# Graph attention on one core: layer-norm shifts on GpSimd, score maxima read from PSUM, one transpose for the score rows, another order in graph 0

## What was changed

The shift of a layer norm is made on GpSimd, in two operations behind the power, and VectorE's operation goes. The maximum is read from PSUM, without a copy and without a diagonal matrix. One transpose of a tile that holds s1 by columns and the maxima gives both the rows of s1 (64 partitions of 128) and the rows for the maximum; it stands behind the third head, where before the rows of s1 came from a product of their own behind the first. The copy that spread the node sum goes. The two factors are two exponentials from one tile of exponents.

In graph 0 TensorE first makes 26 products with the unit matrix, VectorE applies the norm to half of the tiles, maxima and values come ahead of the spread scores (`scores_on_all`), which are made for one head instead of two, GpSimd makes three tiles of head 0, and VectorE copies the first half of the mask.

```diff
-    POOL_FIRST = [0, 3] + [3, 2] * (H // 2 - 1)
+    POOL_FIRST = [3, 3] + [3, 2] * (H // 2 - 1)
...
-            def inverse_roots(half, done):
-                pool.tensor_tensor(rs[:, half, :], var[:, half, :], minus_half[:, :], ALU.pow).then_inc(done, 1)
+            def inverse_roots(n, half, roots, negated, done):
+                pool.tensor_tensor(rs[:, half, :], var[:, half, :], minus_half[:, :], ALU.pow).then_inc(roots, 1)
+                pool.wait_ge(roots, n + 1)
+                pool.tensor_scalar(nrs[:, half, :], rs[:, half, :], -1.0, None, ALU.mult).then_inc(negated, 1)
+                pool.wait_ge(negated, n + 1)
+                pool.tensor_tensor(shift[:, half, :], mv[:, half, :, 0], nrs[:, half, :], ALU.mult).then_inc(done, 1)
...
+            gen(0, 0, 0)
             gen(0, 0, 1)
...
+            for _ in range(WARM):
+                nc.tensor.matmul(acc_flat[1][:, 0:P], ident[:, :], ident[:, :], start=True, stop=True)
...
+            def score_rows(n):
+                pe.wait_ge(s1_kept, n + 1)
                 pe.wait_ge(tmax_done, n + 1)
+                settle(pe)
+                nc.tensor.transpose(rows_ps[0:H * T + H, :], s1n[:, :], ident[:, :]).then_inc(sT_ps, 1)
...
+            def largest(n):
                 pe.wait_ge(wsum_done, n + 1)
+                pe.wait_ge(smax_done, n + 1)
+                settle(pe)
+                nc.tensor.matmul(fps[:, 0:H], smax[top, 0:1].broadcast_to([H, P]), ident[top, top],
+                                 start=True, stop=True).then_inc(m_ps, 1)
...
             scores(0)
+            score_rows(0)
+            largest(0)
+            pe.wait_ge(expo_step, 2)
+            pe.wait_ge(sT_done, 1)
+            node_values(0, 0, T // 2)
+            node_values(0, T // 2, T)
             scores_on_all(0)
-            maxima_by_row(0, fps[:, BANK:])
-            scores_by_row(0, acc_flat[1])
-            largest(0, fps[:, BANK:])
-            node_values(0, 0, T // 2)
-            pe.wait_ge(m_done, 1)
-            node_values(0, T // 2, T)
             mask_transpose(0, 0)
-            pe.wait_ge(sT_done, 1)
-            scores_on_all(1)
...
                     head(b, p, h)
-                    if front and h == 0:
-                        scores_by_row(b + 1, fps)
...
                         if h == 2:
-                            maxima_by_row(b + 1, fps)
+                            score_rows(b + 1)
...
-            def h_rep(n):
-                act.wait_ge(hT_done, n + 1)
-                nc.scalar.activation(hsum_rep[:, :], hsum[:, :].broadcast_to([P, P]), ACT.Copy).then_inc(hrep_done, 1)
...
-                nc.scalar.activation(sT[:, :], ps[0:H, :], ACT.Copy).then_inc(sT_done, 1)
+                nc.scalar.activation(sT[:, :], rows_ps[0:H * T, :], ACT.Copy).then_inc(sT_done, 1)
...
-                nc.scalar.activation(factor[p], expo[:, 0:2, :, :], ACT.Exp).then_inc(exp_done, 1)
+                for c in range(2):
+                    nc.scalar.activation(factor[p][:, c, :, :], expo[:, 0, :, :], ACT.Exp,
+                                         scale=SLOPE if c else 1.0).then_inc(exp_done, 1)
...
                     if front and h == 1:
-                        step = lambda: (rows_out(b + 1, fps), mask_out(b + 1, 1 - p, 0) if post else None)
+                        step = lambda: mask_out(b + 1, 1 - p, 0) if post else None
...
+                    if front and h == 3:
+                        step = lambda: rows_out(b + 1)
+                        at = 4
...
-            def shifts(n, half, roots, done):
-                dve.wait_ge(roots, n + 1)
-                v.scalar_tensor_tensor(shift[:, half, :], mv[:, half, :, 0], -1.0, rs[:, half, :], ALU.mult,
-                                       ALU.mult).then_inc(done, 1)
+            def unit_in_rest():
+                dve.wait_ge(ln_shift, 1)
+                for t in range(R, T):
+                    v.tensor_scalar(xn[:, t, :], x_ln[:, t, :], rs[:, 0, t:t + 1], shift[:, 0, t:t + 1], ALU.mult,
+                                    ALU.add).then_inc(ln_rest, 1)
+            def first_mask_half():
+                dve.wait_ge(mask_ps, 1)
+                v.tensor_scalar(mask[0][:, 0:R, :].rearrange("p r w -> p (r w)"), mps_flat, float(2 ** PACK_SHIFT), None,
+                                ALU.mult).then_inc(mask_done, 1)
...
-            def max_diagonal(n):
-                dve.wait_ge(smax_done, n + 1)
-                v.tensor_scalar(smax_diag[:, :], ident[0:H, 0:H], smax[:, 0:1], None, ALU.mult).then_inc(diag_done, 1)
-            def keep_max(n, ps=fps):
+            def shift_scores(n):
                 dve.wait_ge(m_ps, n + 1)
-                v.tensor_copy(m_bc[:, :], ps[:, 0:H]).then_inc(m_done, 1)
-                m = m_bc[:, :].rearrange("p (a h) -> p a h", a=1).broadcast_to([P, T, H])
+                m = fps[:, 0:H].rearrange("p (a h) -> p a h", a=1).broadcast_to([P, T, H])
```

More of the change, by code:

```diff
@@ L48, in gat_block @@
     PACK_SHIFT = 5
-    CONSTS = 10
+    CONSTS = 9
     LAST_ORDER = [1, 0]
+    WARM = 26
     RHO_CAP = 100.0
@@ L107, in gat_block @@
         ident = sb("ident", [P, P], F32)
-        ones = sb("ones", [H, P], F32)
         minus_half = sb("minus_half", [P, T], F32)
@@ L113, in gat_block @@
         w_s = sb("w_s", [P, 2 * H], F32)
-        w_rep = sb("w_rep", [P, 2, P], F32)
+        w_rep = sb("w_rep", [P, 1, P], F32)
         edge = sb("edge", [P, H], F32)
@@ L124, in gat_block @@
         rs = sb("rs", [P, 2, T], F32)
+        nrs = sb("nrs", [P, 2, T], F32)
         shift = sb("shift", [P, 2, T], F32)
@@ L128, in gat_block @@
         hsum = sb("hsum", [P, 1], F32)
-        hsum_rep = sb("hsum_rep", [P, P], F32)
-        sn = sb("sn", [P, T, 2 * H], F32)
+        s1n = sb("s1n", [P, H * T + H], F32)
+        s2n = sb("s2n", [P, T, H], F32)
         thr = [sb(f"thr{p}", [P, T, H], F32) for p in range(2)]
@@ L133, in gat_block @@
         wsum = [sb(f"wsum{p}", [P, H, V], F32) for p in range(2)]
[L134 to L139, removed]
+        sT = sb("sT", [H * T, P], F32)
+        smax = sb("smax", [H * T + H, 1], F32)
+        expo = sb("expo", [P, 2, T, H], F32)
         rho = [sb(f"rho{p}", [P, T, H], F32) for p in range(2)]
@@ L159, in gat_block @@
         fps = pb("fps", [P, 2 * BANK], F32)
+        rows_ps = fps[:, BANK:BANK + P]
+        top = slice(H * T, H * T + H)
+        s1_cols = s1n[:, 0:H * T].rearrange("p (h t) -> p t h", h=H)
         acc_flat = [a[:, :, :].rearrange("p t c -> p (t c)") for a in acc]
@@ L196, in gat_block @@
         p_roots = sem("p_roots")
+        p_neg = sem("p_neg")
+        ln_neg = sem("ln_neg")
         p_shift = sem("p_shift")
         ln_done = sem("ln_done")
+        ln_rest = sem("ln_rest")
         hT_ps = sem("hT_ps")
         hT_done = sem("hT_done")
-        hrep_done = sem("hrep_done")
         s_ps = sem("s_ps")
@@ L210, in gat_block @@
         tmax_done = sem("tmax_done")
-        tmax_ps = sem("tmax_ps")
         sT_done = sem("sT_done")
         smax_done = sem("smax_done")
-        diag_done = sem("diag_done")
         m_ps = sem("m_ps")
-        m_done = sem("m_done")
         expo_step = sem("expo_step")
@@ L295, in scores_out @@
                 sp.wait_ge(sT_done, n + 1)
-                sp.dma_start(s1_rows[p, :, :], sT[:, :]).then_inc(s1_st, 16)
+                sp.dma_start(s1_rows[p, :, :].rearrange("h (t n) -> (h t) n", n=P), sT[:, :]).then_inc(s1_st, 16)
                 sp.wait_ge(s1_st, (n + 1) * 16)
@@ L323, in load_x_res @@
                 sp.dma_start(tiles(x_res[:, :, :]), nodes(graph(x, n))).then_inc(x_res_ld, 16)
+            scores_out(0, 0)
+            sp.wait_ge(ln_rest, T - R)
             load_x_ln(2, 1)
-            scores_out(0, 0)
             for t_, v in ((gam, gamma), (bet, beta)):
@@ L354, in _ @@
             pool.memset(ident[:, :], 0.0).then_inc(ident_zero, 1)
-            pool.memset(ones[:, :], 1.0).then_inc(consts, 1)
             pool.memset(minus_half[:, :], -0.5).then_inc(consts, 1)
@@ L363, in _ @@
             for b in range(R):
-                pool.wait_ge(consts, 6 + b)
+                pool.wait_ge(consts, 5 + b)
                 pool.affine_select(out=pack[:, :], in_=pack[:, :], compare_op=ALU.not_equal, fill=float(2 ** PACK_BITS[b]),
@@ L385, in gen @@
                                        ALU.mult, ALU.add).then_inc(gen_pool, 1)
-            pool.wait_ge(const_ld, 3 * 16)
+            pool.wait_ge(x_ln_ld, 16)
             load_adj(0)
@@ L391, in _ @@
                 pool.wait_ge(ln_var, n + 1)
-                inverse_roots(n, ln_roots)
+                inverse_roots(n, n, ln_roots, ln_neg, ln_shift)
+            gen(0, 0, 0)
             gen(0, 0, 1)
@@ L408, in batch @@
                         pool.wait_ge(p_var, b)
-                        inverse_roots(1, p_roots)
+                        inverse_roots(b - 1, 1, p_roots, p_neg, p_shift)
                     if h == 3 and ahead:
                         pool.wait_ge(ln_var, b + 3)
```

(118 more changed lines are left out.)

4 lines of the change are left out of this document (removed).

## The computation

```python
h = jnp.maximum(_layernorm(x, axis=-1), 0.0)
Wh = (h @ W).reshape(Bx, Nx, H, HEAD_DIM)
s1 = jnp.einsum('bnhd,d->bnh', Wh, a1)
s2 = jnp.einsum('bnhd,d->bnh', Wh, a2)
e = s1[:, :, None, :] + s2[:, None, :, :] + edge_emb[edge_types]   # edge_types = adj
e = jnp.where(e > 0, e, 0.2 * e)
e = jnp.where((adj == 0)[..., None], -1e9, e)
alpha = jax.nn.softmax(e, axis=2)
o = jnp.einsum('bijh,bjhd->bihd', alpha, Wh).reshape(Bx, Nx, OUT_F)
out = x + jax.nn.elu(_layernorm(o) * ln_gamma + ln_beta)
```

## Baseline

| what | before |
|---|---|
| median of the runs | 517.01 us |
| the profiled execution | 515.93 us |
| span of its profile | 514.1 us |
| VectorE (DVE) busy | 462.1 us, 90% |
| ScalarE (ACT) busy | 455.3 us, 89% |
| GpSimd (POOL) busy | 416.9 us, 81% |
| TensorE (PE) busy | 414.8 us, 81% |

### Its profile

The page is one execution under the profiler, slowest core; times in us unless marked ns, Lnnn a source line. Parts: engine busy times, 40 slices in busy tenths (PEclk is TensorE's granted clock), DMA queues, the critical chain, the costliest instruction groups (busy, mean ns, idle before and its releaser), DMA issues.

```text
span 514.1 us, 15609 instructions
## 1 busy us (share of the span) xinstructions
PE 414.8 (81%) x6544; PEld 387.4 (75%) x6544; DVE 462.1 (90%) x736; ACT 455.3 (89%) x548; POOL 416.9 (81%) x200
## 2 busy tenths in 40 slices
PE   0869999799798798797979979897987997768930
PEld 0547999598687698587978979696976997768930
DVE  4177899899999999998999989999999999997796
ACT  3499999999999999998999989999999999995302
POOL 3129999999878799979999789989999899999401
PEclk9987999889989999997999879989999898997975
DMA  6654939287215913286033933169022422110021
GB/s 116 95 233 123 211 115 166 77 201 134 91 53 178 168 54 124 85 200 133 11 115 125 200 91 125 43 210 156 10 84 85 167 83 84 45 39 1 3 84 41
DMA packets 14387, 56.00 MB, mean 109 GB/s; under 512 B 1584, under 2 KB 1968, under 8 KB 10224
## 3 DMA queue, kind: packets, MB, share of 16 engines
q1 hardware_dynamic: 12144, 46.62, 24.8%
q0 software_dynamic: 2176, 8.39, 16.5%
HBM read 75.71 MB, written 4.46 MB: 156 GB/s over the span
## 4 chain that ended last, share of the span: by engine, by line
ACT 26%; POOL 24%; issue 23%; DVE 13%; PE 12%; DMA 1%; POOLq 0%; DVEq 0%; SPq 0%; ACTq 0%
POOL g L384 22%; ACT g L601 21%; PE mps L524 4%; PE acc L503 4%; DVE g L727 3%; DVE sumg L731 2%; ACT xn L637 2%; ACT mask L621 1%; POOL rs L372 1%; PE fps L471 1%; ACT hT L606 1%; DVE stats L756 1%; DVE summ L746 1%; DMA a<-in_L_gnn_a_dram 1%; ACT sT L616 1%
## 5 line engine op out<-in xcount | busy, mean ns | idle before, releaser
L384 POOL TENSOR_SCALAR g<-s1bc,bigs 128x1024 uint8<-128x1024 f32 x161 | 355.4, 2207 | 42.3 <-DMA s1bc<-s_rows 20.7
L601 ACT ACTIVATE g<-s1bc,bigs 128x1024 fp8e4<-128x1024 f32 x335 | 352.3, 1133 | 0.0
L503 PE MATMUL acc<-xp,g 128*128 128x102 bf16 x4096 | 213.5, 214 | 21.3 <-issue 9.6
L503 PEld LDWEIGHTS acc<-xp,g 128*128 128x128 fp8e4 x4096 | 206.8, 100 | 25.8 <-issue 24.9
L727 DVE TENSOR_TENSOR g<-g,mask 128x2048 uint32<-128x2048 uint32 x64 | 148.4, 2319 | 9.2 <-ACT g L601 5.3
L524 PE MATMUL mps<-xp,mask 128*128 128x136 bf16 x1536 | 125.2, 245 | 31.7 <-DVE summ L746 31.6
L524 PEld LDWEIGHTS mps<-xp,mask 128*128 128x128 fp8e4 x1536 | 120.1, 103 | 33.5 <-issue 33.3
L372 POOL TENSOR_TENSOR rs<-var,minus_half 128x8 f32<-128x8 f32 x16 | 53.4, 3337 | 39.9 <-DVE var L888 31.0
L731 DVE TENSOR_REDUCE sumg<-acc 128x272 f32<-128x816 f32 x64 | 63.7, 996 | 0.0
L645 ACT ACTIVATE agg<-agg,shift,rs 128x128 f32<-128x128 f32 x60 | 23.9, 480 | 27.1 <-DVE shift L766 27.1
L437 PEld LDWEIGHTS mps<-pack,adj 128*128 128x128 fp8e4 x512 | 14.2, 97 | 14.8 <-issue 14.8
(11 more groups left out here) (77 smaller groups left out, 330.5 us busy)
## 6 DMA issues: line engine op xcount, KB each, us to landing
s1bc<-s_rows SPq DMA_DIRECT2D x32, 1024.0 KB, 6.1
adj<-in_adj_dram POOLq DMA_DIRECT2D x8, 1024.0 KB, 15.3
x_res<-in_x_dram SPq DMA_DIRECT2D x9, 512.0 KB, 3.9
x_ln<-in_x_dram SPq DMA_DIRECT2D x7, 512.0 KB, 5.6
out_dram<-x_res SPq DMA_DIRECT2D x7, 512.0 KB, 2.8
out_dram<-x_res SPq DMA_DIRECT2D x2, 256.0 KB, 2.0
s_rows<-sT SPq DMA_DIRECT2D x8, 32.0 KB
w_sb<-in_L_gnn_W_dram SPq DMA_DIRECT2D x1, 64.0 KB, 4.0
```

Of the source, the lines that this page charges most:

```text
L384: pool.tensor_scalar(gu8[:, h % NG, j, :], s1bc[:, h, :], BIG, bigs2[p][:, j, h:h + 1], ALU.mult, ALU.add).then_inc(gen_pool, 1)
L503: last = nc.tensor.matmul(acc[h % 2][:, t, 0:CP].rearrange("p (a c) -> p a c", a=PARTS), g8[:, h % NG, j, t * P:(t + 1) * P], xp16[p][:, j ...
L601: nc.scalar.activation(g8[:, h % NG, j, :], s1, ACT.Relu, bias=bigs2[p][:, j, h:h + 1], scale=BIG, saturate=False).then_inc(gen_act, 1)
```

## On the chip

Change in run time: -0.59%.

| what | before | after |
|---|---|---|
| median of 10 runs | 517.03 us | 512.86 us |
| lowest to highest | 514.95 to 517.91 us | 511.96 to 516.46 us |
| ratio, 95% interval | | 0.9941 (0.9925 to 0.9957) |
| the profiled execution, its span | 515.93, 514.1 us | 514.41, 512.6 us |
| VectorE, ScalarE busy | 462.1, 455.3 us | 457.8, 442.6 us |

The kernel is 0.6% faster; by the ratio that is 517 x 0.0059 = 3.1 us (2.2 to 3.9). 506 us was forecast, so the direction was right and the size about three times too large. The medians differ by 4.2 us, which lies just outside the interval of the ratio; differences are taken from the ratios throughout.

What follows compares the result with a forecast made beforehand. The engines were taken as almost evenly loaded inside the graphs, with ScalarE having the least slack; 517 - 8 (loop) - 3 (start of graph 0) = 506 us, range 499 to 513.

Steps and rivals of the forecast that it cites:

- 8 us from the loop over the graphs: Loop over the graphs: of ScalarE's 2.2 us gain, 1.1 us reaches the end, 7 x 1.1 = 8 us.
- 0.3 us lost at the tail: At the tail: the change gives back 0.3 us; the sum 517 - 8 - 3 does not count it.
- ScalarE has the least slack, and half of its 2.2 us a graph arrives: Inside the graphs: ScalarE gains 2.2 us, 1.1 us expected to reach the end, since the other two engines follow closely.
- VectorE loses the diagonal, 0.70 us, and near 1.5 us a graph in all: Inside the graphs: VectorE loses the diagonal (0.70 us) and smaller operations, near 1.5 us per graph.
- the added GpSimd operations may each wait behind a mask (the way to 519 us): Loop: added GpSimd operations wait 2 us a pair, 4 us per graph; GpSimd's slack goes, end 519 us; chance of slower 0.07.
- about 3 us at the start: Graph 0: broadcast reaches GpSimd near 26 us instead of 35.00, less 6.5 us for three more tiles, leaves about 3 us.
- The halving: Graph 0: warm-up products should halve the 3.60 us of the score products.

## Review

### Why the forecast had the direction right and the gain three times too large

The kernel went from 517.03 to 512.86 us, ratio 0.9941, which is 3.1 us (2.2 to 3.9); forecast were 506 us, as 8 us from the loop over the graphs, 3 us from the start of graph 0, and 0.3 us lost at the tail, which the sum left out. **The main cause of the outcome: the gain is the start of graph 0, and the loop gave almost nothing, because ScalarE, whose relief was to bring it, does not set the loop's time: from the first mask operation of graph 1 to the last of the kernel ScalarE was busy 374.7 us instead of 380.5, and the stretch, called the loop here, took 400.9 us instead of 400.3.** VectorE was relieved too, but part of that went into longer operations beside it and the rest into waiting.

The lead over the kernel before was 2.75 us at the first mask of graph 1 and 2.18 us at the last mask. With the 3.1 us of the runs, 2.75 at the start and 0.7 lost at the tail, about 1 us is left for the loop, where the two profiles show 0.6 us lost. One profile says this only roughly: in those of three later variants with the same code for graph 0 the first mask of graph 1 began at 84.79, 85.44 and 88.22 us, against 85.41 after the change and 88.16 before. Differences between runs below are taken from their ratios to the kernel before and are uncertain by 1.5 to 2 us.

- **Step: ScalarE has the least slack, and half of its 2.2 us a graph arrives.** This step failed. ScalarE did get shorter (busy 455.3 to 442.6 us, 5.8 of it in the loop), but the loop was no shorter for it. The trace after shows it waiting 16.0 us for the transpose of the score rows, which now stands in front of its copy. That wait is not the cause either: with the copy one head later it was gone from the loop and the kernel took 513.54 us, ratio 0.9942, the same. A high busy share, 89%, next to VectorE's 90%, had been taken for the limit. What told them apart was taking work away: VectorE without one operation a graph (the addition of beta, 13.4 us in all) was 5.4 us faster than with the change alone, and without another (a subtraction at another head, 11.5 us in all) 6.9 us.
- **Step: VectorE loses the diagonal, 0.70 us, and near 1.5 us a graph in all.** The operations went, but what they were worth was mis-sized. In the loop the operations that went or were shortened took 18.0 us less, and VectorE's busy time fell by 6.2 us only; it was idle 25.7 us there instead of 18.9, so the 6.2 did not reach the end either. Where the 18.0 us went shows in the rows. The diagonal took 0.22 us where GpSimd was idle; in one middle graph its 0.70 us ended with a GpSimd tile, at 239.98 and 239.96 us. Without it the mask behind it met the next tile and took 2.87 us instead of 2.27. Over the kernel the 64 masks grew by 6.1 us. With four GpSimd tiles of twenty left out in each middle graph, the same 701 VectorE operations took 9.6 us less and the kernel 507.38 us, 6.5 us below the change: GpSimd's tiles do lengthen VectorE's operations. That run also shortens GpSimd's own queue, so how much of the 6.5 us is this contention is not shown. Which wait kept the 6.2 us from arriving stays open.
- **Step: the added GpSimd operations may each wait behind a mask (the way to 519 us).** It did not come. The added pair took 13.7 us over the kernel, but the power ahead of it fell from 53.4 to 40.0 us, so the three together took 53.7, as the power alone before. In one middle graph the power began together with a mask and took 1.67 us, where it had taken 3.81; why it is held up less was not tested. With the shifts back on VectorE the kernel took 515.01 us, 0.8 us more, within the uncertainty.
- **Step: about 3 us at the start.** The size came out: 2.3 us at the first mask, 2.75 at the end of graph 0. The working holds in part. GpSimd began at 25.75 us, as forecast near 26, and ended its nine tiles 2.4 us before the six of the kernel before. The halving held only in part: the score products took 2.29 us. The first mask, though, was held by VectorE's own queue, which the forecast did not count: it waited 3.77 us for the node values, and its two splits of the values took 6.5 us beside GpSimd's tiles instead of 4.9. Without the 26 unit products the kernel took 516.19 us, 1.7 us more than with them, at the edge of the uncertainty.
- **Step: 0.3 us lost at the tail.** It was 0.7 us.

The range, 499 to 513, rested on a loop gain of at least a few microseconds. By the ratio the time is 517 x 0.9941 = 514.0 us, outside; that the median, 512.86 us, lies just inside is luck, for the term that was to bring most of the gain brought almost nothing.

### What to carry to other kernels

A duration in a trace is work plus waiting: before a removed operation is credited with it, look for the same operation where its neighbours are idle, and at what ended at the same moment. In a loop where several engines are near 90% busy, do not pick the limit by busy share or by one chain; take a piece of work away from one engine at a time and measure. In this kernel such a piece on VectorE gave 40 and 60% of its recorded time, and ScalarE's gave about nothing. Where two engines hold each other up, leaving tiles out on one can shorten the other as much as removing an operation there; here the tiles were left out and not made by a third engine, which would have to pay for them.

### What the runs showed of the hardware that was not expected

GpSimd's tile took 1.12 us where nothing held it up and averaged 2.14 us after the change. By these two numbers nearly half of its recorded busy time is an estimated wait, though spans on GpSimd are rough; a tile of the kernel before that took 3.11 us beside a mask shows where it goes.

The speed that the unit products bought did not last. The score products behind them took 1.96 to 3.25 us in the profiles with them, and 3.60 without. In the profile after the change the unit products ended at 11.81 us, eight transposes (1.09 us) and a wait of 1.20 us followed, and the granted clock fell in the middle of the score products, which took 2.29 us: it was 0.87 on average from 14 to 16 us and 0.50, which is 1.2 GHz, from 16 to 23 us. The node values took 3.79 us in that stretch. In the kernel before they took 2.05 us at 1.00, and two longer groups of products, of 3.62 and 2.06 us, stood shortly ahead of them. VectorE waited 3.77 us for them, so the new order gave back some of its gain at the start; without the unit products they took 3.43 us in the same new order. The Trainium skill (TensorE: Matmul & The Clock Gate, What's actually happening) says that the array's clock is throttled by default and released by activity, which fits the two durations of the node values. Reading the granted clock has a trap: it showed 1.00 for the first score products of graph 0 both where they took 3.60 us and where they took 1.96, so at the very start the durations decide.
